# Edge-gated graph layer: order of VectorE's work on the first chunks, and TensorE's waits there

## What was changed

VectorE scales chunk 1 right behind chunk 0, makes the first two tiles of its `sel` for group 0 itself, finds the ones of chunk 1 and forms its low half. Then come the counts of chunk 0 (`first_counted`), the scaling and the ones of chunk 2, and the additions to the counts of chunks 1 and 2; `edge_index` comes behind all that, ahead of chunk 3. ScalarE reports each tile of `sel` where it reported four, and TensorE waits by tile in the wide chunks 1 to 6. The loads into raw buffers 0 and 1 for chunk 2 wait for the counts, as before, which now come later; the pairs are loaded behind the fourth tile of chunk 0 where they came behind the first. Before its first product TensorE multiplies a tile of zeros ten times; nothing reads what this writes.

```diff
+HEAD = 2
+WARM = 10
+        def selected(s, t=TC - 1):
+            return TC * (s - WIDE) + t + 1 - HEAD
 ...
             def load_adj(g, c):
                 s = slot(g, c)
-                if s >= RAW_BUFS:
-                    sp.wait_ge(ind_made, s + 1 - RAW_BUFS)
+                if RAW_BUFS <= s < RAW_BUFS + WIDE:
+                    sp.wait_ge(first_counted, s + 1 - RAW_BUFS)
+                elif s >= RAW_BUFS:
+                    sp.wait_ge(ind_made, s + 1 - RAW_BUFS - WIDE)
 ...
-                if t == 0:
+                if t == TC - 1:
                     sp.dma_start(pair_sb[:], pairs.rearrange("(p t) c -> p t c", t=ET)).then_inc(pairs_in, 16)
 ...
         def _(dve):
+            def scale_chunk(c):
+                b = c % X_BUFS
+                dve.wait_ge(x_in[b], 16 * (c // X_BUFS + (0 if b == 0 else 1)))
+                scale_x(dve, TC * c, TC, TC + c - 1)
+            def low_parts(c):
+                for t in range(TC):
+                    low_part(dve, TC * c + t)
+            nc.vector.memset(ind[:, 1, 0], 0.0).then_inc(warm_made, 1)
             for t in range(TC):
 ...
                 low_part(dve, t)
+            scale_chunk(1)
+            b = slot(0, 1) % RAW_BUFS
+            dve.wait_ge(adj_in[b], 16)
+            for t in range(HEAD):
+                n = TC + t
+                nc.vector.tensor_scalar(sel[:, slot(0, 1) % SEL_BUFS, t], adj_raw[:, b, t], 1.0, down[:, n:n + 1],
+                                        ALU.is_equal, ALU.mult).then_inc(tile_selected, 1)
+            dve.wait_ge(warmed, 1)
             for g in range(WIDE):
-                nc.vector.tensor_scalar(count[:, g], adj_raw[:, g], 1.0, None, ALU.is_equal).then_inc(ind_made, 1)
+                find_edges(dve, g, 1)
+            low_parts(1)
+            for g in range(WIDE):
+                nc.vector.tensor_scalar(count[:, g], adj_raw[:, g], 1.0, None, ALU.is_equal).then_inc(first_counted, 1)
+            scale_chunk(2)
+            for g in range(WIDE):
+                add_edges(dve, g, 1)
+                find_edges(dve, g, 2)
+            low_parts(2)
+            for g in range(WIDE):
+                add_edges(dve, g, 2)
             edge_index(dve)
-            for c in range(1, CH):
+            for c in range(3, CH):
 ...
             def select(g, c):
-                for t in range(TC):
+                for t in range(HEAD if s == WIDE else 0, TC):
                     n = TC * c + t
-                    last = nc.scalar.activation(...)
-                last.then_inc(sel_made, 1)
+                    nc.scalar.activation(...).then_inc(sel_made, 1)
 ...
+                pe.wait_ge(warm_made, 1)
+                for _ in range(WARM):
+                    last = nc.tensor.matmul(ps_cnt[:], ind[:, 1, 0, 0:P], ind[:, 1, 0], start=True, stop=True)
+                last.then_inc(warmed, 1)
 ...
                 for c in range(1, CH - 1):
-                    pe.wait_ge(hi_made, TC * (c + 1))
                     for g in range(WIDE):
                         s = slot(g, c)
-                        pe.wait_ge(sel_made, s + 1 - WIDE)
                         for t in range(TC):
+                            pe.wait_ge(hi_made, TC * c + t + 1)
+                            if s == WIDE and t < HEAD:
+                                pe.wait_ge(tile_selected, WIDE * TC + t + 1)
+                            else:
+                                pe.wait_ge(sel_made, selected(s, t))
                             products(g, t, TC * c + t, x_hi, s % SEL_BUFS)
```

More of the change, by code:

```diff
@@ L199, in build @@
         tile_selected = sem("tile_selected")
+        first_counted = sem("first_counted")
+        warm_made = sem("warm_made")
+        warmed = sem("warmed")
         sel_made = sem("sel_made")
@@ L518, in find_edges @@
             if s >= WIDE + IND_BUFS:
-                dve.wait_ge(sel_made, s + 1 - WIDE - IND_BUFS)
+                dve.wait_ge(sel_made, selected(s - IND_BUFS))
                 dve.wait_ge(ind_added, adds_of_slot(s - IND_BUFS))
@@ L528, in add_edges @@
             before_this = adds_before(g, c)
-            dve.wait_ge(ind_made, s + 1)
+            dve.wait_ge(ind_made, s + 1 - WIDE)
+            if s < 2 * WIDE:
+                dve.wait_ge(first_counted, g + 1)
             if g >= WIDE and c == 1:
@@ L864, in _ @@
                 low_part(dve, t)
-            for g in range(WIDE):
-                nc.vector.tensor_scalar(count[:, g], adj_raw[:, g], 1.0, None, ALU.is_equal).then_inc(ind_made, 1)
+            scale_chunk(1)
[6 more added lines that the diff above has]
+            dve.wait_ge(warmed, 1)
+            for g in range(WIDE):
+                find_edges(dve, g, 1)
[9 more added lines that the diff above has]
+                add_edges(dve, g, 2)
             edge_index(dve)
-            for c in range(1, CH):
-                b = c % X_BUFS
-                dve.wait_ge(x_in[b], 16 * (c // X_BUFS + (0 if b == 0 else 1)))
-                scale_x(dve, TC * c, TC, TC + c - 1)
+            for c in range(3, CH):
+                scale_chunk(c)
                 for g in range(WIDE):
@@ L874, in _ @@
                     add_edges(dve, g, c)
-                for t in range(TC):
-                    low_part(dve, TC * c + t)
+                low_parts(c)
             dve.wait_ge(diag_in, 16)
@@ L939, in select @@
                 s = slot(g, c)
-                act.wait_ge(ind_made, s + 1)
+                act.wait_ge(ind_made, s + 1 - WIDE)
                 if g < WIDE:
@@ L952, in select @@
                     act.wait_ge(sel_used, (CH - 1) * (g - 1) + c + 1 + CH - SEL_BUFS)
-                for t in range(TC):
+                for t in range(HEAD if s == WIDE else 0, TC):
                     n = TC * c + t
-                    last = nc.scalar.activation(sel[:, s % SEL_BUFS, t], ind[:, s % IND_BUFS, t], ACT.Copy,
-                                                scale=down[:, n:n + 1])
-                last.then_inc(sel_made, 1)
+                    nc.scalar.activation(sel[:, s % SEL_BUFS, t], ind[:, s % IND_BUFS, t], ACT.Copy,
+                                         scale=down[:, n:n + 1]).then_inc(sel_made, 1)
             for t in range(TC):
@@ L1105, in multiply_wide @@
                     s = slot(g, c)
-                    pe.wait_ge(sel_made, s + 1 - WIDE)
+                    pe.wait_ge(sel_made, selected(s))
                     for k in range(KB):
@@ L1126, in multiply_group @@
                 for c in range(CH):
-                    pe.wait_ge(sel_made, slot(g, c) + 1 - WIDE)
+                    pe.wait_ge(sel_made, selected(slot(g, c)))
                     if c == count_at:
```

## What the kernel has to compute

```python
q = (x[sub] @ Wq.T + bq).reshape(-1, 8, 64)
k = (x[obj] @ Wk.T + bk).reshape(-1, 8, 64)
att = ((q * k).sum(-1) / 8).T
scores = zeros((8, n, n)).at[:, sub, obj].set(att)
scores = where(adj == 0, -inf, scores)
scores = scores.at[:, di, di].set(1e-07)
attn = softmax(scores, axis=2)
out = layernorm(x + (attn.sum(0) / 8) @ x, axis=-1)
```

## Baseline

| what | value |
|---|---|
| time, median of 3 runs | 493.46 us (493.12 to 493.64) |
| time of the profiled execution | 493.61 us |
| its span in the trace | 492.1 us |
| TensorE busy | 461.8 us, 94% of the span, 2220 matmuls |
| VectorE busy | 304.0 us, 62% |
| ScalarE busy | 247.9 us, 50% |
| GpSimd busy | 135.2 us, 27% |
| TensorE on the chain that ended last | 87% |
| granted TensorE clock, 40 slices | full but for the 3rd slice (0.7), the 4th (0.9), a little in the 1st and the last |

### One profiled run, no edit

How to read it: one execution, slowest core, us unless ns; L and a number is a source line. 1 busy time by engine, 2 the same in 40 slices (tenths; PEclk the granted TensorE clock), 3 DMA queues, 4 the chain that set the end, 5 groups by cost and what they waited for, 6 DMA issues and landing times.

```text
span 492.1 us, 6126 instructions
## 1 busy us (share of the span) xinstructions
PE 461.8 (94%) x2220; PEld 211.6 (43%) x2220; DVE 304.0 (62%) x529; ACT 247.9 (50%) x395; POOL 135.2 (27%) x111
## 2 busy tenths in 40 slices
PE   5769999999999999999999999999999999999960
PEld 2324444444444444444454444444544444444420
DVE  5999999820874828716688337823387724781363
ACT  2277644645565846842328436921358543684031
POOL 1388888887888400000020000000000000000121
PEclk9979999999999999999999999999999999999995
DMA  8999997541486776942239956940447762740133
GB/s 267 411 358 353 350 324 256 173 170 26 147 301 217 277 322 212 365 192 87 86 104 358 402 203 225 406 185 0 172 102 242 278 234 89 235 190 2 43 123 113
DMA packets 36192, 105.79 MB, mean 215 GB/s; under 512 B 8962, under 2 KB 9087, under 8 KB 28226
## 3 DMA queue, kind: packets, MB, share of 16 engines
q1 hardware_dynamic: 20194, 86.61, 48.5%
q10 hardware_dynamic: 12736, 16.81, 9.4%
q0 software_dynamic: 3232, 1.98, 2.8%
HBM read 88.22 MB, written 17.33 MB: 214 GB/s over the span
## 4 chain that ended last, share of the span: by engine, by line
PE 87%; DVE 5%; DMA 3%; issue 2%; ACT 2%; DVEq 0%; POOLq 0%; SPq 0%; POOL 0%
PE ps_g L1148 32%; PE ps_g L1149 32%; PE ps_g L1076 9%; PE ps_a L1076 4%; PE ps_b L1076 2%; PE ps_cnt L1076 2%; PE ps_a L1189 1%; DMA x_space<-x 1%; ACT sel L955 1%; DMA x_space<-g_table,ends 1%; DVE row_max L559 1%; PE ps_g L1122 1%; PE ps_g L1121 1%; DVE y_row L478 1%; DVE sel L862 1%
## 5 line engine op out<-in xcount | busy, mean ns | idle before, releaser
L1148 PE MATMUL ps_g<-x_hi,sel 128*128 128x512 f16 x768 | 291.4, 379 | 0.6 <-ACT sel L955 0.6
L1149 PE MATMUL ps_g<-x_lo,sel 128*128 128x512 f16 x768 | 291.3, 379 | 0.0
L955 ACT ACTIVATE sel<-ind,down 128x512 bf16<-128x512 bf16 x248 | 156.2, 708 | 117.6 <-DVE ind L522 70.3
L364 POOL DMA_INDIRECT adj_val<-adj_t,adj_index x80 | 122.2, 1527 | 41.7 <-issue 24.1
L1148 PEld LDWEIGHTS ps_g<-x_hi,sel 128*128 128x128 bf16 x768 | 75.0, 98 | 90.7 <-ACT sel L955 1.1
L1149 PEld LDWEIGHTS ps_g<-x_lo,sel 128*128 128x128 bf16 x768 | 75.0, 98 | 89.5 <-issue 0.7
L522 DVE TENSOR_SCALAR ind<-adj_raw 128x2048 bf16<-128x2048 f32 x62 | 77.1, 1244 | 23.8 <-ACT sel L955 15.2
L537 DVE TENSOR_TENSOR count<-count,ind 128x2048 bf16<-128x2048 bf16 x50 | 61.3, 1225 | 1.7
L394 POOL COPY ends<-edge_sb 128x2 int32 x1 | 0.2, 182 | 193.9 <-DMA nd_table<-nd_row 193.9
L1076 PE MATMUL ps_g<-x_hi,sel 128*128 128x512 f16 x112 | 29.0, 413 | 12.7 <-ACT sel L955 6.8
L478 DVE SCALAR_TENSOR_TENSOR y_row<-g_row,w_off,x_row 128x512 f32<-128x512 f32 x32 | 23.6, 739 | 25.3 <-ACT x_row L1009 15.7
(11 more groups left out here) (226 smaller groups left out, 290.8 us busy)
## 6 DMA issues: line engine op xcount, KB each, us to landing
adj_raw<-adj_t SPq DMA_DIRECT2D x62, 1024.0 KB, 7.1
x_row<-x SPq DMA_DIRECT2D x8, 1024.0 KB, 6.5
x_space<-x SPq DMA_DIRECT2D x7, 1024.0 KB, 13.8
g_table<-g_row ACTq DMA_DIRECT2D x7, 1024.0 KB, 7.1
out<-y_row ACTq DMA_DIRECT2D x7, 1024.0 KB, 10.5
adj_raw<-adj_t SPq DMA_DIRECT2D x8, 256.0 KB, 5.7
adj_val<-adj_t,adj_index POOLq DMA_INDIRECT x80, 5.9
x_space<-x SPq DMA_DIRECT2D x4, 256.0 KB, 5.4
```

What stands on the lines that cost most here:

```text
L364: pool.indirect_dma_start(out=adj_val[:, c:c + 1], out_offset=None, in_=adj_flat, in_offset=bass.IndirectOffsetOnAxis(ap=adj_index[:, c:c ...
L955: last = nc.scalar.activation(sel[:, s % SEL_BUFS, t], ind[:, s % IND_BUFS, t], ACT.Copy, scale=down[:, n:n + 1])
L1148: nc.tensor.matmul(ps_g[k][:], w, x_hi[:, n], start=(n == 0), stop=False)
L1149: last = nc.tensor.matmul(ps_g[k][:], w, x_lo[:, n], start=False, stop=(n == NT - 1))
```

## A guess before measuring

TensorE, 94% busy, was taken to bound the kernel. Savings of 6.5 (gap), 2.5 (clock) and 1.2 us (zeros) made about 10.2, with 1.5 given back: 493.5 - 10.2 + 1.5 = 484.8 us, between 482.4 and 488.4.

## Measured

Change in run time: -1.2%.

The changed kernel takes 487.19 us, median of four runs, against 493.39 us before: ratio 0.988, 95% interval 0.9862 to 0.9899. That is 6.2 us less. The four runs lie in two clusters, 485.63 and 485.96, and 488.41 and 488.52 us; the four of before lie between 493.12 and 493.64 us. In the 22 runs of the kernel before that stood beside the experiments, it spread from 492.23 to 494.65 us, with mean granted clocks from 0.975 to 0.982; what varies there is not shown, as a single execution of it was traced. The profiled run, 485.96 us with a span of 484.4, is of the lower cluster.

What follows compares the result with a forecast made beforehand.

Steps and rivals of the forecast that it cites:

- The gap before chunk 1: TensorE's 6.80 us wait before chunk 1 at 28.36 us: 0.3 us of it would stay, 6.5 saved.
- The low clock behind the gap: At the start of chunk 1, 16 matmuls take 5.98 us against about 3.45 at full clock: 2.5 us saved.
- The zeros: Before the first tile, ten products of zeros raise the clock, so chunk 0 ends about 1.2 us sooner.
- The later loads of chunk 2: Loads for chunk 2 start some 9 us later but land before VectorE wants them; no cost.
- The late addresses: Addresses near 42 us, not 20, delay the 80 gathers; TensorE waits 0 to 4 us at their sum, 1.5 taken.
- its slower case: TensorE held over 10 us at the sum, low clock behind, chunk 2 gap some 3 us: about 496 us; slower: 0.02.

## Afterwards

### Why the prediction was right in direction and too hopeful by 2.4 us

Forecast were 484.8 us, range 482.4 to 488.4; measured 487.19, with two of the four runs just above the range. The main cause of the gain is VectorE's order: chunk 1 no longer waits for the counts of chunk 0 and the address arithmetic, so TensorE's gap of 6.80 us ahead of it falls to 0.37 and 0.64 us, and the matmuls behind it run at full clock. The order alone, without zeros and waits by tile, had chunk 1 start at 24.06 us for 28.36 before and 20.39 in the changed kernel, and gave 487.73 us. What kept the rest of the gain from the time is the late address arithmetic: with the wait that it causes taken away, by moving TensorE's sum over the gathered values one chunk later, the kernel took 484.31 us.

- *The gap before chunk 1, 6.5 us saved.* Right in kind, somewhat large: 0.3 us of waiting were forecast to stay, and 1.0 stayed. VectorE stood 1.05 us at 15.5 us for the load of chunk 1's x, so the powers came at 19.6 us.
- *The low clock behind the gap, 2.5 us.* Right. With the gap of the old kernel filled by 28 products of zeros, the first 16 matmuls of chunk 1 took 3.62 us for 5.98, 2.4 us less, and the time fell by 1.8 us (ratio 0.9958, 0.9945 to 0.9972). (The forecast's 3.45 us for 16 matmuls at full clock is their distance alone, without the end of the last, hence its 2.5.) The trace has matmuls of 512 columns 0.43 us apart at the half clock, 1.2 GHz, and 0.22 us apart at 2.4. The Trainium skill, "TensorE: Matmul & The Clock Gate", Part 1, calls the throttled clock the default that activity releases, and gives 426.7 and 215.7 ns for these distances; the trace agrees with both.
- *The zeros, 1.2 us.* Too much. They brought the end of chunk 0 forward by 1.5 us (its last matmul starts at 19.64 for 21.18 us), but chunk 1's selection wasn't ready yet. Taken out of the changed kernel they made no difference that can be measured (487.50 us); taken out of the kernel with the sum moved, 0.7 us by the medians (485.04 for 484.31, on different chips and with overlapping intervals).
- *The later loads of chunk 2 cost nothing.* Right at chunk 2, which started without a wait. But VectorE waited 0.60 us for one of them, and in the trace this wait lies on the chain that leads to the late addresses; so up to 0.6 us of TensorE's wait at the sum can be put down to it, which no run tests. At the start of the third group 9.1 us of the forecast 10.2 had been won.
- *The late addresses give 1.5 us back.* The mechanism was right, and the profiled run came close: last gather at 185.0 us (forecast 183), landing 3.2 us later (3 to 6), VectorE's wait 5.3 us (5), TensorE's 1.53 (1.5). That the last agrees so well is partly luck: 1.5 was picked from 0 to 4, and the gathers ended 2 us later than forecast while TensorE was over 1 us later too. This is still the step that failed in size. It counted a wait and no low clock behind it, which the prediction named only for its slower case. Moving the sum took 2.9 us off the median, not 1.5. In half the runs the kernel took 2.7 us longer. In a run of 488.15 us of the kernel without the zeros, the wait was 2.41 us, and eight matmuls behind it ran at half clock. That the changed kernel's own upper runs are the same thing is inferred: they have that run's mean clock, 0.983, and none of them was traced. With the wait removed, by the later sum with or without the zeros or by earlier addresses, none of 15 runs lay in an upper cluster.

The sum as measured: 9.1 us won at the front instead of 10.2, 2.9 given back at the median instead of 1.5, together the 6.2 us measured instead of 8.7. The 9.1 comes from one pair of traces and the 2.9 from medians of two sessions, so that they add up exactly is partly chance; within that pair of traces, 9.1 less the wait of 1.53 is 7.6 of the 7.7 us between the spans.

How the sum hid the other parts is worth a look. From the address arithmetic on, 80 gathers issued one after another take some 142 us, and VectorE needs about 1 us more once they have landed, so TensorE's sum came at 189.4 to 191.2 us in the three traces that have it in its old place and the addresses that late, and being earlier at TensorE doesn't bring it forward. The kernels that have the addresses at 42 to 43 us and the sum in its old place took 487.2 to 487.7 us at the median, although chunk 2 started at 34.9 us in one and at 37.9 in another.

### What to carry to other kernels

When work is moved behind a more urgent piece, follow what it feeds on other engines to the first place where the bottleneck engine reads it: here 1.6 us of address arithmetic start a chain of 142 us on GpSimd. Count the slack of such a chain from end to end. Before, the last gather went out at 164.8 us, landings took 2.6 to 8.5 us, VectorE read the values at 191.9, and TensorE wanted the sum 3.8 us after VectorE had it: 22 to 28 us of slack by these rows. The change used 29, as the last gather went out 20.2 us later and TensorE came 9.1 us sooner. VectorE's last step before the sum, in the kernel before:

```profile
L600 DVE CAST live_total<-live_sum x1: 156/156/156, 192.8 to 192.8; 125x1 bf16<-125x1 f32 x1
```

A wait that is forecast for TensorE should be priced twice, once as it is and once with the low clock behind it; where the wait varies from run to run, the times can fall into clusters. Where the late result can be read later at no cost, as with the sum here, moving the reader is enough: 484.31 us, not told apart from the 484.70 with the addresses earlier.

### What the runs showed of the hardware

- The granted clock stayed full behind waits of TensorE of 1.42 us (the new order alone) and 1.53 us (the changed kernel), and stood at 0.50 for about 3 us behind one of 2.41 us (the changed kernel without zeros); behind that of 6.80 us in the kernel before, where it stood at 0.50 too, 16 matmuls took 5.98 us, and 3.62 with that wait filled. Each of these is one trace.
- Products of zeros kept and raised the clock as real ones do: 28 of them, 0.22 us apart, held it through the gap of the old kernel, and behind ten at the start, 0.42 us apart, matmuls were 0.22 us apart from the first or second real one on.
- Without them, the number of matmuls at the half-clock distance at the start differed between traces: 8 in the kernel before, and 7, 13 and 14 in three kernels with the new order and no zeros.
- The same 80 gathers took 144.5 us from first to last issue when started at 20.3 us, 146.8 from 29.0 and 142.0 from 43.0, with a median of 1.60, 1.61 and 1.21 us each and 0.30 us between two of them: only the latest start made some of it up, 2.5 us.
